# A vision block with a selective scan and experts on one core: products that nothing reads, in four rests of TensorE

### Which function is being tuned?

```python
h = tok(x, W, b, alpha_w, alpha_a)      # quantized 16x16 patches, 64 images -> (64, 64, 192)
h = h + attn(layernorm(h), ...)         # in_proj, conv of 3 taps, silu, softplus(delta), B and C,
                                        # h_t = exp(dt*A) * h_(t-1) + dt*b_t*x_t ; y_t = sum(h_t*c_t)
                                        # with 16 states, skip by D_param, gate silu(z), out_proj
h = h + ffn(layernorm(h), ...)          # 8 experts in 4 groups, best 2 of each token, and one shared expert
```

### What was edited?

A helper `run_on(bank, n)` issues n products of a 128x128 block of the token weights with 512 of their columns, in bf16, into a bank of PSUM that is free at that point. Nothing reads these products. There are 20 ahead of the first embedding, 20 ahead of the first turn and 20 ahead of the first delta projection (all in the run-in), 12 in slot 5 of bodies 1 to 6, 12 in slot 10 of bodies 1 to 7, and 24 between the last out_proj and the last turn (the run-out). In slot 5 the wait for the low part of the input now stands behind the wait for h1 and the new products.

```diff
+            def run_on(bank, n):
+                for _ in range(n):
+                    mm(bank[:, 0:CH], tok_wq[:, 0:P], tok_wq[:, 0:CH], start=True, stop=True)
...
                 if step == 0:
                     pe.wait_ge(s_in_ready, 2)
-                    pe.wait_ge(s_xc_lo, c + 1)
                     if post:
                         pe.wait_ge(s_h1_ready, c - 1)
+                        run_on(F[3], 12)
+                    pe.wait_ge(s_xc_lo, c + 1)
                     wait(pe, s_bc_ready, c)
...
                 for k in range(EX):
                     if post and slot == DOWN[k]:
                         expert_down(i - 1, k, pre)
+                if post and slot == UP[0]:
+                    run_on(F[3], 12)
...
             last.then_inc(s_top_spread, 1)
+            run_on(pb[1], 20)
             embed(0, 0, False)
             embed(0, 1, False)
             pe.wait_ge(s_in_diag, 1)
             mm(pw[:, 0:2 * P], ones, yg[:, P:3 * P], start=True, stop=True).then_inc(s_in_spread, 1)
+            run_on(pb[1], 20)
             turn1(0)
             in_x(0)
             in_z(0)
+            run_on(pb[1], 20)
             for step in range(3):
                 delta_bc(0, step, False)
...
             out_proj(c, 0)
             out_proj(c, 1)
+            pe.wait_ge(s_h_ready, NU * n_chunks)
+            run_on(pb[0], 24)
             turn2(c, False)
```

### What did one profiled run look like?

One profiled execution on the slowest core, in us unless ns is written; L12 is line 12 of the kernel. 1 busy time (PEld: TensorE's weight loads), 2 busy tenths in 40 slices (PEclk: granted clock), 3 DMA queues, 4 the chain that ended last, 5 costly groups with the idle time before them and its releaser, 6 DMA issues.

```text
span 814.2 us, 11160 instructions
## 1 busy us (share of the span) xinstructions
PE 606.7 (75%) x3082; PEld 342.3 (42%) x3082; DVE 619.7 (76%) x985; ACT 486.1 (60%) x735; POOL 587.5 (72%) x499
## 2 busy tenths in 40 slices
PE   2434614577987899859987898779877986899597
PEld 1212201243554456425643564345534553355255
DVE  5526898678889878888888878888888888786142
ACT  3386659277567855686568746784677564432211
POOL 0104669868987898598968896789778988997122
PEclk9755655889999799999999999999999997799699
DMA  8223224212723263224432363234123324341021
GB/s 339 105 55 129 65 79 155 77 43 93 236 92 98 87 227 109 97 85 130 168 118 66 128 206 97 84 132 129 66 78 128 131 78 124 105 133 54 0 79 45
DMA packets 42887, 90.60 MB, mean 111 GB/s; under 512 B 5568, under 2 KB 28480, under 8 KB 41568
## 3 DMA queue, kind: packets, MB, share of 16 engines
q1 hardware_dynamic: 42848, 90.18, 33.7%
HBM read 85.57 MB, written 3.54 MB: 109 GB/s over the span
## 4 chain that ended last, share of the span: by engine, by line
PE 25%; issue 24%; POOL 21%; DVE 17%; ACT 9%; DMA 2%; SPq 1%; POOLq 1%; DVEq 0%; ACTq 0%
POOL hc L1591 11%; POOL work L1610 4%; PE pf L755 4%; PE pf L529 4%; DVE hs L1248 3%; PE pg L529 3%; PE pf L673 2%; DVE pb L1240 2%; POOL ya L1599 2%; PE pg L641 2%; PE pf L566 2%; DVE stats L1163 2%; DVE pb L1243 1%; ACT xs L862 1%; PE pf L688 1%
## 5 line engine op out<-in xcount | busy, mean ns | idle before, releaser
L1248 DVE TENSOR_TENSOR_SCAN hs<-decay,pb 128x512 f32<-128x512 f32 x192 | 234.4, 1221 | 38.1 <-ACT decay L983 9.1
L1591 POOL TENSOR_TENSOR hc<-hs,cg 128x512 f32<-128x512 f32 x168 | 223.3, 1330 | 51.4 <-DVE hs L1248 48.0
L1599 POOL TENSOR_TENSOR ya<-ya,hc 128x512 f32<-128x512 f32 x144 | 182.8, 1270 | 11.3
L755 PE MATMUL pf<-w,work 128*128 128x192 f32 x576 | 109.8, 334 | 15.3 <-POOL work L1610 14.7
L755 PEld LDWEIGHTS pf<-w,work 128*128 128x128 f32 x576 | 94.5, 191 | 35.3 <-POOL work L1610 32.4
L1610 POOL TENSOR_TENSOR work<-work,cwg 128x512 f32<-128x512 f32 x64 | 81.3, 1270 | 32.5 <-DMA cwg<-cw_home 17.8
L983 ACT ACTIVATE decay<-dt,a_neg 128x504 f32<-128x504 f32 x128 | 90.0, 705 | 19.9 <-DVE hs L1248 10.4
L628 PE MATMUL pb<-bc,sel 96*128 96x512 bf16 x128 | 56.1, 438 | 55.3 <-DVE hs L1248 50.3
L1240 DVE TENSOR_TENSOR pb<-pb,ut 128x512 f32<-128x512 f32 x128 | 87.6, 685 | 10.9 <-PE pb L628 10.7
L1591 POOL TENSOR_TENSOR ya<-hs,cg 128x512 f32<-128x512 f32 x24 | 30.3, 1272 | 62.9 <-DVE hs L1248 45.3
L1023 ACT ACTIVATE work<-pf,half_unscale 128x512 f32<-128x512 f32 x40 | 27.3, 683 | 76.9 <-PE pf L529 76.9
(11 more groups left out here) (207 smaller groups left out, 1204.6 us busy)
## 6 DMA issues: line engine op xcount, KB each, us to landing
cg<-c_home SPq DMA_DIRECT2D x64, 512.0 KB, 3.7
cg<-c_home SPq DMA_DIRECT2D x128, 128.0 KB, 3.9
cwg<-cw_home SPq DMA_DIRECT2D x32, 512.0 KB, 4.3
xs<-in_x_dram SPq DMA_DIRECT2D x8, 1536.0 KB, 7.8
out_dram<-h SPq DMA_DIRECT2D x8, 384.0 KB, 2.6
work<-in_w_dram SPq DMA_DIRECT2D x2, 1152.0 KB, 12.5
w<-in_w_dram SPq DMA_DIRECT2D x1, 864.0 KB, 15.3
cg<-in_in_w_dram SPq DMA_DIRECT2D x1, 704.0 KB, 8.0
```

The costliest lines, as they stand in the source:

```text
L755: last = mm(tok_tile(2, tt), eh[k % 2][:, tt * P:(tt + 1) * P], w2[:, e, :], start=False, stop=(k == EX - 1), skip_group_check=True)
L1248: v.tensor_tensor_scan(hs[u % H_RING], decay[u % A_RING], b[:], 0.0, ALU.mult, ALU.add).then_inc(s_h_ready, 1)
L1591: g.tensor_tensor(dst, hs[u % H_RING], cg[slot][:, j, :], ALU.mult).then_inc(s_hc_ready, 1)
L1599: g.tensor_tensor(ya[:, j, :], ya[:, j, :], hc[j], ALU.add).then_inc(s_y_added, 1)
```

### How fast was the old version?

| what | value |
|---|---|
| median of 3 runs | 818.31 us |
| profiled execution / its span | 815.96 us / 814.2 us |
| busy: TensorE, VectorE, ScalarE, GpSimd | 75%, 76%, 60%, 72% |
| granted clock of TensorE, whole span | 0.872 |
| granted clock, 40 to 60 us and 60 to 80 us | 0.58, 0.50 |
| granted clock, 300 to 380 us | 0.94 |
| granted clock, 760 to 780 us | 0.58 |

### What was expected?

The prediction took TensorE's rests, which lower its clock, as the limit. Gains of about 10, 3, 3 and 1.5 us sum to 17.5 us; GpSimd and VectorE take back about 3.5 us, giving 804 us, range 794 to 816.

### What happened to the run time?

Slower: a run takes 0.61% more time than it did.

The changed kernel takes 821.75 us (median of 12 runs) against 817.28 us before: a ratio of 1.0061, with an interval of 1.0043 to 1.008. It is a little slower, and not the 804 us that was forecast.

The account below looks back on a forecast made before the run.

Parts of the forecast that it names:

- Slot 10: Twelve products fill TensorE's 3.02 us rest there, holding the clock: 1.5 us in each of 7 bodies, about 10 us.
- the 0.216 us for a product: Time per product read from ten in a body's expert slots (2.16 us); twelve of 512 columns were put at 2.6 us.
- the eight products of 1.47 us: Products after busy work, compared with the eight token products after slot 10's rest, 2.56 us: 1.1 us to gain.
- Slot 5: Products fill 2.6 us of a 4.93 us rest; the clock may still fall: 0.5 us in 6 bodies, 3 us.
- the slack behind VectorE and GpSimd: In slot 5, what follows the rest was said to have slack behind these engines; 0.5 us per body was counted.
- Run-in and run-out: Run-in: embedding products and in_x at twice the clock, 3 us; run-out: gate from 2.33 to 1.1 us, plus transposes, 1.5 us.
- The rival that was named: Clock falls anyway; twelve products take 5.2 us in slot 10, 833 us in all; chance 0.05 of over 1% slower.
- the allowance of 3.5 us: Over the whole kernel, GpSimd and VectorE, busy for 85% of the middle, take back about 3.5 us of the gain.

### Why was the prediction wrong?

**The main cause of the measured time is where TensorE's loop lies in its program.** The forecast counted time on the engines only and had no term for the program itself. The added products of the run-in, 120 recorded instructions, move the start of TensorE's loop, and those of slots 5 and 10 lengthen it from 1,639 to 1,735 recorded instructions. After that its code is loaded anew, in 16 KB blocks, in every round, and after each of the two returns TensorE stands still twice: 1.64 and 2.71 us, then 2.02 and 3.02 us. The scans of all later slots wait for it. With 40 more instructions ahead of the loop, and everything else kept, the loads in the second and third round and the stops were gone, and the time fell from 821.75 to 811.18 us. With TensorE's loop written out in a straight line, and all products kept, it was 812.16 us. With only the products of the run-in and run-out, and the loop at its old length, the same stops were there and the time was 828.74 us. So the length of the loop alone does not decide. The stops cost some 10 us, more than the 5 to 7 us that the products brought.

A count of blocks agrees with all four programs. It is an estimate from the recorded instructions, which takes 256 to a block: in the changed kernel the loads ahead of the first return come about that far apart (from 179 to 2,259 recorded instructions, eight steps of 260 on average). There the second stop comes 22 recorded instructions after the return, which puts the end of a block near 705.

```
program                                   loop begins   ends   blocks touched   stops after a return
before                                         564      2203        7               no
changed                                        683      2418        8               yes
products of run-in and run-out alone           684      2323        8               yes
changed, loop moved by 40                      723      2458        7               no
```

By this count a loop that touches seven blocks was kept and one that touches eight was not. The count is fitted and not shown to be the rule: both loops that were loaded anew also begin some 22 recorded instructions ahead of a block's end, and both that were kept begin over 100 ahead of one. The longer loop at its old place (564 to 2,299) would touch eight blocks and begin far from a block's end, and so tell the two apart; that was not tried. The Trainium skill, in "Runtime: NRT & Kernel Launch", section "Instruction fetch mechanics", has the block at 16 KiB or 256 instructions and the store of TensorE at 128 KiB, which is eight blocks, and says that a taken branch to a place outside the current window of two pages has to wait for a fetch of that page. The 16 KB and the stops in these traces agree with it; a window of two pages does not, since the kernel before went back twice over a loop of 1,639 recorded instructions without a load, and the measurement decides.

**Slot 10: right in kind, sized at more than twice its worth.** The forecast was 1.5 us in each of 7 bodies, 10 us. With the twelve products of slot 10 alone, and TensorE's program in a straight line so that nothing is loaded again, the kernel took 813.32 us, against 817.73 us for a straight line without products: about 4 us. The clock was held, since the token products fell to 1.47 us in every body. But in the profiled run before, they were slow only in 5 of the 7 bodies (2.47 to 2.77 us; 1.47 in the other two), and the forecast had taken one of them for all seven. And in a body compared in detail, the first down products of the experts came 1.65 us sooner, the next ones met a wait of 1.42 us for GpSimd, and 0.7 us of lead was left from the third on. That such waits took the rest in the other bodies too is argued from this one. Two readings behind the term were loose, and nothing hangs on them: the 0.216 us for a product came from the run-out and not from a body's expert slot, and the eight products of 1.47 us were others of the same size.

**Slot 5: sized at 3 us, worth nothing measurable.** Alone, its products gave a ratio of 0.9993 (0.9973 to 1.0014) to the kernel before. In one body of the changed kernel, 2.06 us of idle time were left behind the twelve products and the first delta product still took 0.63 us, as at the low clock before. With the products of slot 5 alone it fell to 0.42 us in all six bodies, and the time did not move with it: that fits the slack behind VectorE and GpSimd that the forecast named and yet counted 3 us beside.

**Run-in and run-out: sized at 4.5 us, worth nothing that shows.** With all products and TensorE's loop in a straight line the ratio was 0.9937, with those of slot 10 alone 0.9941, so the other places together add nothing that can be measured. With the loop moved by 40 instructions the first chunk's last scan ended 0.2 us sooner than before, and the run-out from the last scan to the end took 65.6 us in both. Three lines of the changed kernel's timeline of TensorE, run-in:

```profile
16.62 2.15 PE L571 MATMUL pf<-tok_wq,xq 128*128 128x192 bf16 x24 [1.22 <-ACT xq L882]
...
27.86 0.61 PE L553 MATMUL pf<-ident,xh 128*128 128x128 f16 x4 [3.44 <-ACT xh L894]
...
32.38 1.46 PE L534 MATMUL pf<-x_parts,in_hi 128*128 128x512 f16 x3 [1.60 <-ACT x_parts L901]
```

The embedding did fall, from 4.02 to 2.15 us, but the next step on VectorE had waited only 0.27 us for it before:

```profile
21.39 1.14 DVE L1155 SCALAR_TENSOR_TENSOR h<-pf,neg_alpha,tok_b 128x384 f32<-128x384 f32 x2 [0.27 <-PE pf L566]
```

VectorE was busy with the weights until then, and this small wait was all that a faster embedding could give. The chain of work that ended last showed TensorE there, yet its neighbour was 0.27 us behind. After the second group of products TensorE still rested 3.44 us, and the three products of in_x took 1.46 us as before. The run-out went the same way:

```profile
761.93 5.35 PE L527 MATMUL pb<-tok_wq 128*128 128x512 bf16 x24
769.11 0.40 PE L553 MATMUL pg<-ident,xh 128*128 128x128 f16 x4 [1.82 <-ACT xh L894]
...
770.82 0.61 PE L553 MATMUL pg<-ident,xl 128*128 128x128 f16 x4 [0.98 <-POOL xl L1583]
...
773.60 1.46 PE L534 MATMUL pg<-x_parts,in_hi 128*32 128x512 f16 x3 [1.60 <-ACT x_parts L901]
```

The first transposes ran at the 2.4 GHz level (0.40 us for four); after two short rests the clock was down (0.61 us for four of the same form), and the gate's products took 1.46 us for three, as before.

**The rival that was named did not come.** It had the clock fall under the added products, with 5.2 us for twelve and 833 us in all. Twelve took 2.75 us, and the scan behind those of slot 10 was still awaited for 0.42 us.

Without the stops the change is worth 5 to 7 us (a ratio of 0.9937 in a straight line, 0.9913 with the loop moved), about half of the 14 us forecast or less: of the 17.5 us counted in all four places, the allowance of 3.5 us for what other engines take back was too small. With the stops it is a loss of 0.6%.

### What carries over to other kernels?

A change that adds instructions to a looping engine has a price outside the engines' busy time: compare the instruction rows of the DMA queues, and look for waits put down to "issue" right after each return of the loop. Before such a change is judged, run it once with the loop moved by some instructions (40 here) or written out in a straight line. For products that only hold the clock, price each place by the wait of the next engine there: embedding products that ran 1.9 us faster gave no more than the 0.27 us that VectorE had waited for them.

### What did the runs show of the hardware that was not expected?

- Moving TensorE's loop by 40 instructions, with work added, took 10.6 us off (821.75 to 811.18 us). The time of a kernel can hang on where its loop begins.
- TensorE's loop of 1,639 recorded instructions went through its second and third round without one load of code; writing it out in a straight line changed nothing (0.9989, 0.9971 to 1.0006). The changed kernel in a straight line loads 26 blocks over its run and shows no such stop: here the stops came with the return of the loop, not with the loading of code by itself.
- In the run-out of the changed kernel, 5.35 us of dense products were followed by two short rests, 1.82 and 0.98 us, with 0.7 us of transposes between them; behind the second rest the granted clock was at its 1.2 GHz level (four transposes took 0.61 us in place of 0.40).
